# Cosine product put back in its PSUM bank, values multiplied unnormalised, own load semaphores, more warming and new orders

**Profiler page.** One profiled execution on the slowest core, in us unless ns is written; L12 is line 12 of the kernel. 1 busy time (PEld: TensorE's weight loads), 2 busy tenths in 40 slices (PEclk: granted clock), 3 DMA queues, 4 the chain that ended last, 5 costly groups with the idle time before them and its releaser, 6 DMA issues.

```text
span 204.2 us, 6553 instructions; the slowest of 8 cores (198.3 to 204.2 us)
## 1 busy us (share of the span) xinstructions
PE 177.2 (87%) x2466; PEld 128.0 (63%) x2466; DVE 159.7 (78%) x348; ACT 143.3 (70%) x392; POOL 111.6 (55%) x195
## 2 busy tenths in 40 slices
PE   8189969987999988999989788799999899799990
PEld 2154337655788875776854476488676556579990
DVE  1416997999779994569959886895999999965683
ACT  0054555795788895797869756979985989799730
POOL 5310730205163682689987783860699887413363
PEclk9658996999999997999999999999999999999997
DMA  4571956866000000000002112001002002021001
GB/s 97 109 286 52 245 166 122 239 196 235 10 3 3 3 3 3 3 0 3 3 3 53 25 31 51 0 3 29 0 3 55 2 0 55 0 55 27 3 0 53
DMA packets 9050, 11.37 MB, mean 56 GB/s; under 512 B 1550, under 2 KB 6200, under 8 KB 9020
## 3 DMA queue, kind: packets, MB, share of 16 engines
q1 hardware_dynamic: 8588, 10.75, 19.7%
q10 hardware_dynamic: 432, 0.21, 0.5%
HBM read 7.29 MB, written 1.84 MB: 45 GB/s over the span
## 4 chain that ended last, share of the span: by engine, by line
PE 38%; DVE 26%; POOL 17%; issue 7%; ACT 5%; DMA 4%; ACTq 1%; POOLq 0%; DVEq 0%
PE pair L620 34%; DVE work L972 6%; POOL rn L1218 5%; PE pair L623 4%; DMA cols<-in_cols 4%; DVE gm L1085 4%; POOL work L1218 4%; DVE ss L1129 3%; DVE rot L972 2%; DVE wexp L972 2%; DVE wm L1149 2%; POOL rstdl L1218 2%; POOL rstd L1218 1%; DVE s L1095 1%; DVE gate L1202 1%
## 5 line engine op out<-in xcount | busy, mean ns | idle before, releaser
L1085 DVE TENSOR_REDUCE gm<-pair 128x2 f32<-128x1024 f32 x32 | 37.4, 1215 | 3.5 <-PE pair L620 3.1
L620 PE MATMUL pair<-vt,probs 128*64 128x65 f32 x1024 | 36.7, 227 | 2.4 <-issue 1.4
L620 PEld LDWEIGHTS pair<-vt,probs 128*64 128x64 f32 x1024 | 32.9, 140 | 7.9 <-issue 5.0
L825 ACT ACTIVATE probs<-pair 128x1024 f32<-128x1024 f32 x32 | 32.4, 1022 | 5.4 <-PE pair L620 5.1
L1218 POOL TENSOR_TENSOR rn<-rn,neg_half 128x8 f32<-128x8 f32 x16 | 27.5, 1722 | 1.3
L620 PE MATMUL pair<-wqkv,h_t 128*128 128x512 f32 x48 | 25.4, 622 | 0.1
L825 ACT ACTIVATE wexp<-pair,wm 128x128 f32<-128x128 f32 x64 | 22.6, 372 | 0.6 <-DVE wm L1149 0.5
L972 DVE TENSOR_TENSOR work<-pair,rot 128x512 f32<-128x512 f32 x32 | 20.9, 678 | 0.0
L1218 POOL TENSOR_TENSOR work<-work,rn 128x512 f32<-128x512 f32 x16 | 17.6, 1106 | 2.7 <-DVE work L972 2.4
L825 ACT ACTIVATE q_stack<-pair 2x256 bf16<-2x256 f32 (+1 forms) x34 | 12.8, 382 | 4.8 <-PE pair L620 4.3
L825 ACT ACT_TABLE_LOAD x6 | 7.7, 1283 | 10.5 <-PE pair L623 10.4
(11 more groups left out here) (161 smaller groups left out, 393.4 us busy)
## 6 DMA issues: line engine op xcount, KB each, us to landing
v_mix<-v_nat SPq DMA_DIRECT2D x14, 128.0 KB, 2.3
wqkv<-in_wqkv SPq DMA_DIRECT2D x2, 768.0 KB, 9.3
spread<-in_spread SPq DMA_DIRECT2D x2, 384.0 KB, 8.5
parts_scratch<-shared SPq DMA_DIRECT2D x2, 384.0 KB, 4.5
w<-in_w SPq DMA_DIRECT2D x2, 341.0 KB, 8.6
parts_scratch<-shared SPq DMA_DIRECT2D x2, 256.0 KB, 4.7
work<-in_tables SPq DMA_DIRECT2D x1, 512.0 KB, 4.7
wo<-in_wo SPq DMA_DIRECT2D x2, 256.0 KB, 7.7
```

The costliest lines, as they stand in the source:

```text
L620: return pe.matmul(b_out, lhsT, rhs, start=start, stop=stop, skip_group_check=True)
L825: return act.activation(dst, src, fn, **kw)
L1085: m = dve.tensor_reduce(gm[:, i % STEP_BUFFERS, s % 2, :], bank("max", s, k), AX, ALU.max, negate=True)
```

**Starting point.**

| what | value |
|---|---|
| median of 3 runs | 208.75 us (206.75 to 209.03) |
| the profiled execution, time of its own | 206.26 us |
| its span on the slowest core | 204.2 us (cores 198.3 to 204.2) |
| PE busy | 177.2 us, 87% |
| VectorE (DVE) busy | 159.7 us, 78% |
| ScalarE (ACT) busy | 143.3 us, 70% |
| GpSimd (POOL) busy | 111.6 us, 55% |
| chain that ended last, by engine | PE 38%, DVE 26%, POOL 17%, issue 7%, ACT 5%, DMA 4% |

**Task.**

```python
def attn(x):                       # 16 heads of 8, keys and values of the whole sequence
    xn = ln(x, g1, b1)
    score = softmax(q(xn) @ k(xn).T)
    out = mix(score @ v(xn), qv(xn))       # second softmax, over 8 "R" values
    out = x + out @ Wf + bf
    return out + relu(ln(out, g2, b2) @ Wr1 + br1) @ Wr2 + br2

def layer(x):                      # twice
    q, k, v = split(shift_token(x) @ wqkv)             # 8 heads of 64
    q, k = l2norm(q) * q_scale, l2norm(k) * k_scale
    q = q * cos * scale + rotate_half(q) * sin * scale  # k likewise, with / scale
    attn = softmax(mask(q @ k.T * 8))                  # 64 queries see 128 keys
    x = x + (attn @ v) @ wo
    h = ln(shift_token(x)) @ w1 + b1
    a, g = split(h)
    return x + (a * gelu(g)) @ w2 + b2

x = layernorm(x + attn(x))
x = layernorm(x + layer(layer(x)))
```

**Change tried.** The identity, the columns and the first weights get a semaphore each, the weights on another queue. ScalarE's table is loaded ahead by `warm`. The warming numbers become 29 ahead of the first piece (and it is now executed) and 31 on later ones, where 12 were executed. The rotation tables are loaded into their places (a second time for the second layer) and scaled in 8 pieces, one for each layer and tile, where 8 instructions in one piece scaled them. The cosine product is written over the product `q` or `k` in its PSUM bank, and the sum takes it from there. The values carry a column of ones, so that the matmul gives the row sums too; the weights go unnormalised into it, with queries as output rows; `o_norm` divides the result, and four transposes (`oT`) turn it for `wo`. The orders of all engines and the PSUM banks are new.

```diff
     "PE": """
-        x_turn.1+23@0 x_turn.0@1 proj.0+3@0 proj.1@1 spread.0.0+9@0 spread.0.1@1 spread.1.0@2 ...
+        x_turn.1+29@0 x_turn.0+2@1 proj.0+3@0 proj.1@1 spread.0.0+10@0 spread.3.0@1 spread.0.1@2 ...
     "ACT": """
-        load_first x_feat.1 x_feat.0 hi.0 hi.1 ...
+        load_ident load_cols warm x_feat.1 x_feat.0 hi.0 hi.1 ...
...
-        first_loads = [(ident[:, :], t["ident"]), (wqk_tmp, t["w_all"][:, 0:2 * D]), (cols[:, :], t["cols"])]
+        first_loads = {"load_ident": (ident[:, :], t["ident"]), "load_cols": (cols[:, :], t["cols"])}
         early_loads = {
+            "load_wqk": [(wqk_tmp, t["w_all"][:, 0:2 * D])],
...
-        layer_loads = [(tab, t["tables"]), (flat[:, 1536:2048], ...), ...]
+        layer_loads = [(rot[0][:, :, :, :], t["tables"]), (scl[:, :], ...), ...]
+        layer_loads.append((rot[1][:, :, :, :], t["tables"]))
...
-                      "wipe": [(v_mix[:, 0, :, :], 0.0), (h_t[:, 0:1], 0.0)]}
+                      "wipe": [(v_nat[:, :, :, DH], 1.0), (v_mix[:, 0, :, :], 0.0), (h_t[:, 0:1], 0.0)]}
...
-                pe.wait_ge(*upto("load_first"))
+                pe.wait_ge(*upto("load_ident"))
                 for name in orders["PE"]:
-                    if name != orders["PE"][0]:
-                        warm(p.heat[name])
+                    warm(p.heat[name])
...
                     elif kind == "pT":
-                        pe.wait_ge(*upto("wnorm", l, j, r))
+                        pe.wait_ge(*upto("wexp", l, j, r))
...
                     elif kind == "o":
-                        l, j, w = ix
-                        for c in range(PAIRS):
-                            for r in range(2):
-                                m = mm(z[64 * r:64 * r + 64, c * 64:(c + 1) * 64], (v_nat if w else v_mix)[:, j % 2, 2 * c + r, :],
-                                       p_t[:, j % 2, r * PAIRS + c, 64 * w:64 * w + 64])
+                        l, j, r = ix
+                        for c in range(PAIRS):
+                            for w in range(2):
+                                m = mm(z[64 * w:64 * w + 64, c * (DH + 1):(c + 1) * (DH + 1)],
+                                       p_t[:, j % 2, r * PAIRS + c, 64 * w:64 * w + 64], (v_nat if w else v_mix)[:, j % 2, 2 * c + r, :])
+                    elif kind == "oT":
+                        for c in range(PAIRS):
+                            m = turn(z[:, c * P:(c + 1) * P], o_n[:, j % 2, c, :, :].rearrange("p r d -> p (r d)"))
...
-                            m = A(wexp[:, k, :], z[:, c * P:(c + 1) * P], ACT.Exp, bias=wm[:, j % 2, k:k + 1],
-                                  accum_out=wsum[:, j % 2, k:k + 1])
+                            m = A(wexp[:, k, :], z[:, c * P:(c + 1) * P], ACT.Exp, bias=wm[:, j % 2, k:k + 1])
...
                     elif kind == "o_f":
-                        m = A(o_f[:, j % 2, :, 64 * w:64 * w + 64],
-                              bank("o", l, j, w)[:, 0:PAIRS * 64].rearrange("p (c q) -> p c q", c=PAIRS), ACT.Copy)
+                        m = A(o_f[:, j % 2, :, :], bank("oT", l, j).rearrange("p (c q) -> p c q", c=PAIRS), ACT.Copy)
...
                     elif kind == "tables":
-                        for l in range(LAYERS):
-                            for c in range(4):
-                                m = TT(rot[l][:, c, :, :], tab[:, c, :, :],
-                                       scl[:, l, c, :].unsqueeze(1).broadcast_to([P, T, DH]), ALU.mult)
+                        x = rot[l][:, :, j, :]
+                        m = TT(x, x, scl[:, :].rearrange("p (l c d) -> p l c d", l=LAYERS, c=4)[:, l], ALU.mult)
...
                     elif kind in ("sin", "cos"):
-                        m = TT(work[:, j % 2, int(kind == "cos"), a, :].rearrange(...), z, w, ALU.mult)
+                        to = bank("qk", l, j, a) if kind == "cos" else work[:, j % 2, 0, a, :]
+                        m = TT(to.rearrange(...), z, w, ALU.mult)
                     elif kind == "turn":
-                        x = work[:, j % 2, 1, a, :]
-                        m = TT(x, x, work[:, j % 2, 0, a, :], ALU.add)
+                        m = TT(work[:, j % 2, 1, a, :], bank("qk", l, j, a), work[:, j % 2, 0, a, :], ALU.add)
...
-                    elif kind == "wnorm":
-                        dve.reciprocal(wsum[:, j % 2, here], wsum[:, j % 2, here]).then_inc(sem(name), 1)
-                        x = wexp[:, here, :]
-                        m = TT(x, x, wsum[:, j % 2, here].unsqueeze(2).broadcast_to([P, PAIRS, P]), ALU.mult)
+                    elif kind == "o_norm":
+                        z = bank("o", l, j, r)[:, 0:PAIRS * (DH + 1)].rearrange("p (c d) -> p c d", c=PAIRS)
+                        dve.reciprocal(wsum[:, j % 2, here], z[:, :, DH]).then_inc(sem(name), 1)
+                        m = TT(o_n[:, j % 2, :, r, :], z[:, :, 0:DH], wsum[:, j % 2, here].unsqueeze(2).broadcast_to([P, PAIRS, DH]),
+                               ALU.mult)
```

More of the change, by code:

```diff
@@ L69 @@
     "PE": """
[L70 to L77, removed]
@@ L96 @@
[L96 to L99, removed]
+        x_turn.1+29@0 x_turn.0+2@1 proj.0+3@0 proj.1@1 spread.0.0+10@0 spread.3.0@1 spread.0.1@2 spread.1.0@3 spread.3.1@1
@@ new lines @@
+        max.0.0@45 spread.1.1@0 max.3.0@23 spread.2.0@1 spread.2.1@0 max.1.0@45 max.1.1@23 out_turn@6 max.2.0+3@01 gturn.0.0+2@4
+        v_proj@5 gturn.1.0+2@4 max.3.1@01 st.1.0@23 max.5.0+5@23 st.2.0@45 max.4.0+2@01 pv.1.0@6 max.2.1@23 st.0.0@45
+        max.0.1+1@01 gturn.2.0+1@6 max.6.0@45 max.7.0@23 st.4.0+2@01 pv.2.0@6 max.5.1@23 gturn.0.1@0 gturn.1.1@1 max.2.2@45
+        pv.4.0@6 max.4.1@23 gturn.3.0@7 st.5.0@01 max.0.2@45 pv.0.0@6 st.3.0@23 max.1.2@01 st.7.0@67 pv.5.0@4 st.0.1@23
+        max.7.1@01 max.3.2@67 gturn.0.2@5 pv.3.0@4 st.6.0@23 max.6.1@01 pv.0.1@5 max.4.2@67 st.3.1@23 max.7.2@45 pv.7.0@0
@@ new lines @@
+        tables.0.0 lsum.2 ln2_norm.1 sin.0.0.1 attsum.2.0 ssq.0.0.1 attsum.2.1 sin.0.0.0 ssq.0.0.0 cos.0.0.1 turn.0.0.1 res1.2
+        tables.0.1 res3.1 cos.0.0.0 ln2_stats.2 ln3_stats.1 turn.0.0.0 ln2_norm.2 ln3_norm.1 rden.3 lmax.3 lsum.3 ssq.0.1.0
+        sin.0.1.0 res3.2 cos.0.1.0 ln3_stats.2 attsum.3.1 wmax.0.0.0 attsum.3.0 ln3_norm.2 wmax.0.0.1 turn.0.1.0 res1.3
+        tables.1.0 ln2_stats.3 ssq.0.1.1 sin.0.1.1 cos.0.1.1 ln2_norm.3 turn.0.1.1 ssq.0.2.1 sin.0.2.1 ssq.0.2.0 o_norm.0.0.1
@@ new lines @@
+        o_norm.0.0.0 tables.0.3 res3.3 ln3_stats.3 cos.0.2.1 sin.0.2.0 ln3_norm.3 wmax.0.1.1 y.0.0 turn.0.2.1 wmax.0.1.0
+        lnl_stats.0.0 cos.0.2.0 turn.0.2.0 lnl_norm.0.0 ssq.0.3.1 sin.0.3.1 o_norm.0.1.1 cos.0.3.1 turn.0.3.1 o_norm.0.1.0
+        sin.0.3.0 ssq.0.3.0 wmax.0.2.1 cos.0.3.0 gated.0.0.2 gated.0.0.1 turn.0.3.0 y.0.1 gated.0.0.0 wmax.0.2.0 lnl_stats.0.1
+        x_next.0.0 lnl_norm.0.1 tables.1.2 wmax.0.3.1 wmax.0.3.0 o_norm.0.2.0 o_norm.0.2.1 sin.1.0.0 ssq.1.0.0 cos.1.0.0
+        sin.1.0.1 ssq.1.0.1 turn.1.0.0 y.0.2 o_norm.0.3.0 o_norm.0.3.1 lnl_stats.0.2 cos.1.0.1 gated.0.1.2 gated.0.1.1
@@ new lines @@
+        lnl_norm.0.2 gated.0.1.0 y.0.3 turn.1.0.1 x_next.0.1 lnl_stats.0.3 lnl_norm.0.3 gated.0.2.1 gated.0.2.0 gated.0.2.2
+        ssq.1.1.1 sin.1.1.1 wmax.1.0.0 x_next.0.2 cos.1.1.1 turn.1.1.1 wmax.1.0.1 gated.0.3.2 ssq.1.1.0 gated.0.3.0 gated.0.3.1
+        sin.1.1.0 cos.1.1.0 turn.1.1.0 x_next.0.3 ssq.1.2.1 sin.1.2.1 cos.1.2.1 turn.1.2.1 ssq.1.2.0 sin.1.2.0 cos.1.2.0
+        wmax.1.1.0 turn.1.2.0 o_norm.1.0.1 wmax.1.1.1 o_norm.1.0.0 ssq.1.3.1 sin.1.3.0 ssq.1.3.0 sin.1.3.1 cos.1.3.0 turn.1.3.0
@@ new lines @@
+        cos.1.3.1 turn.1.3.1 wmax.1.2.0 wmax.1.2.1 o_norm.1.1.0 o_norm.1.1.1 y.1.0 lnl_stats.1.0 wmax.1.3.1 wmax.1.3.0
+        lnl_norm.1.0 o_norm.1.2.0 y.1.1 o_norm.1.2.1 lnl_stats.1.1 o_norm.1.3.1 o_norm.1.3.0 lnl_norm.1.1 y.1.2 lnl_stats.1.2
+        y.1.3 lnl_norm.1.2 lnl_stats.1.3 gated.1.0.2 gated.1.0.1 gated.1.1.0 gated.1.0.0 gated.1.1.2 lnl_norm.1.3 gated.1.1.1
+        x_next.1.0 gated.1.2.1 ln4_stats.0 x_next.1.1 ln4_stats.1 gated.1.2.0 gated.1.2.2 gated.1.3.1 gated.1.3.2 gated.1.3.0
@@ L210, in follow @@
                 freed_by[i] = self.info[name][3]
+LOADS = 6
 def plan_setup(p):
     add = p.add
-    add(("load_first",), "ACT")
+    add(("load_ident",), "ACT")
+    add(("load_cols",), "ACT")
     add(("warm",), "ACT", table="exp")
+    add(("load_wqk",), "SP")
     for u in range(2):
@@ L221, in plan_setup @@
         add((kind,), "SP")
-    for k in range(5):
+    for k in range(LOADS):
         add(("load_layers", k), "SP", [("stack", a, QUADS - 1) for a in range(2)])
     add(("clear",), "POOL")
-    add(("edge",), "DVE", [("load_first",)])
+    add(("edge",), "DVE", [("load_ident",)])
     add(("wipe",), "POOL")
-    add(("weigh",), "DVE", [("load_first",)])
+    add(("weigh",), "DVE", [("load_wqk",), ("load_cols",)])
     add(("squares",), "DVE", [("load_mirror",)])
@@ L240, in plan_setup @@
     add(("mir_sub",), "POOL", [("mir_dot",)])
-    add(("tables",), "DVE", [("qv_sum", 1), ("load_layers", 0)])
+    for l in range(LAYERS):
```

(44 more changed lines are left out.)

199 lines of the change are left out of this document (98 added, 101 removed).

**Forecast.** The prediction took no single engine to bound the layers, all being 70 to 83% busy. From 208.75 us it took 1.5 (start), 2 (tables) and 4 (layers), giving 201.25, said as 201.5 us, range 195.5 to 207.

**Effect.** New time over old: 0.9661, so faster.

| what | before | after |
|---|---|---|
| median, runs side by side on one chip | 208.22 us (206.75 to 209.03) | 201.38 us (200.11 to 208.97) |
| ratio after / before | | 0.9661, 95% interval 0.9564 to 0.9759 |
| the profiled execution, time of its own | 206.26 us | 200.78 us |
| its span on the slowest core | 204.2 us | 199.0 us (cores 192.7 to 199.0) |
| PE / DVE / ACT busy | 177.2 / 159.7 / 143.3 us | 184.4 / 150.2 / 135.7 us |

The kernel became 3.4% faster.

A forecast was written before the change was run, and what follows sets the result against it.

The forecast's parts named there:

- the start: Kernel's start: 29 warming matmuls fill PE's wait, table load off the path (-1.3 us), projection some 1.5 us shorter; net -1.5 us.
- the layers: Layers: accumulator reads leave ACT, half-size normalisation frees 6 us of DVE, PE gets 32 transposes; net -4 us.
- The prediction's own price: At the start, a warming matmul costs 0.29 us or less (2.58 us for 9).
- The accumulator reads: In the layers, the accumulator reads leave ACT, counted as 13.6 us.
- The price: In the layers, PE gets 32 transposes of at most 0.28 us, up to 9 us, where it is busy 83%.
- The tables and the cosine: Eight table products on DVE, 5.2 us in one block, spread: -2 us; cosine change in the layers: at most 1 us of DVE.
- The other side: PE limits the layers through transposes and extra warming, and new orders stall: 211 us; slower by over 1% had chance 0.11.

**Why the total was right and the steps were not.**

The median after was 201.4 us, the prediction 201.5. That the two agree so closely is luck: the start was forecast as a gain and lost time, the layers and the orders together gave more than was counted, and the two misses cancelled.

**The main cause.** The main cause that the runs show: the kernel became faster because the weights of the layers go from exp straight to their turn on PE: the normalisation, 12.6 us of DVE's work, and the accumulator reads no longer stand before it. With these two left out of the old kernel and nothing else changed, its time fell to 0.9759 (0.9623 to 0.9895), about 5 us. Against that, 13 dummy matmuls too many at the start cost 4.4 us. How much of the rest the new orders give by themselves was not isolated.

**The start: wrong in sign.** The prediction counted 1.5 us of gain: 29 warming matmuls that fill the wait for the columns' load and run past its end by a little over 1 us, a table load off the path, and a projection at full clock. The last two came: the projection took 1.97 us instead of 3.75, with a granted clock of 1.00 instead of 0.75 over the first 14 us of the profiled cores. The warming did not. The prediction's own price does not give its little over 1 us: 12 warming matmuls stood there already and ended at 5.0 us, and 29 more at 0.29 us end at 13.4 us, 3.8 us past the 9.6 us at which the wait had ended. And the change had ended that wait earlier: with a semaphore for each load the columns landed at 4.4 us instead of 9.55, and DVE had the input of the first transposes finished at 7.9 us. On the slowest core the warming matmuls step by 0.43 us until about 6.4 us, and only then by 0.21 us, so that 41 of them last until 12.4 us, 4.5 us past that.

The projection thus ended no earlier (15.5 us, 15.1 before, medians over the cores), and the delay grew behind it: the last copy of the search's stacked keys and queries was issued 2.5 us later than before (30.0 against 27.5 us, medians over the cores), and PE waited up to 3.1 us for such a copy, 2.9 us on the slowest core, a wait that the old kernel did not have. With 16 instead of 29 and nothing else changed the kernel took 196.97 us (0.9465 of the kernel before, interval 0.9404 to 0.9525). So the 13 superfluous matmuls cost 4.4 us in the medians; in the traces of the slowest cores 2.8 us directly and 2.1 us by the longer wait for the copy. Nor was the start a gain for the old kernel: with the new semaphores, the early table load and 16 + 2 warming matmuls alone it took 1.0017 of its time (0.996 to 1.0075), although its projection ended 2.5 us earlier. The search that followed gave the gain back, with a granted clock of 0.77 to 1.00 from 34 to 56 us, where the old kernel had 0.92 to 1.00; what of it is the clock was not separated.

The Trainium skill, page "TensorE: Matmul & The Clock Gate", section "What's actually happening", says that "the default state is throttled, and activity releases the throttle". The step of the warming matmuls agrees: 0.43 us, the 1.2 GHz level, until about 6.4 us on the slowest core, and 0.21 us, the 2.4 GHz level, behind that.

**The layers: the right cause, its size open.** The prediction counted 4 us for accumulator reads that leave ACT, a normalisation of half the size for DVE and a little latency, against 32 more transposes. Two runs show that this relief moves the time, each with its kernel's orders otherwise untouched. Without normalisation and accumulator, and with no division in their place, the old kernel became about 5 us faster, as said. With both added to the new kernel and the division kept, the time rose to 1.0349 of the kernel before (1.0252 to 1.0445), some 14 us above the new kernel. In both the difference lies behind the search: from the end of the search's last value matmul to the end, the old kernel took 101.6 us and without normalisation 97.0, the new kernel 99.1 us and with normalisation 112.4 (medians over the cores).

The prediction had put this down to freed engine time above all, and a little latency. The old kernel's trace agrees: PE waited there only 0.3 us for the normalised weights, but longer for other results of DVE. Its waits for DVE were 5.2 us between 105 and 180 us, 3.1 us with the normalisation left out and 1.8 us in the new kernel (medians over the cores), and its whole idle time in that stretch was 8.7, 5.8 and 3.1 us on the slowest cores. The normalisations themselves (`DVE wexp`) stand in the chain that ended last, with 2% of the span, in the page before:

```profile
PE pair L620 34%; DVE work L972 6%; POOL rn L1218 5%; PE pair L623 4%; DMA cols<-in_cols 4%; DVE gm L1085 4%; POOL work L1218 4%; DVE ss L1129 3%; DVE rot L972 2%; DVE wexp L972 2%; DVE wm L1149 2%; POOL rstdl L1218 2%; POOL rstd L1218 1%; DVE s L1095 1%; DVE gate L1202 1%
```

In the new orders it is the turn that has no slack: with the normalisation added there, PE waited 10.9 us for the normalised weights and their reciprocals. The runs don't separate the length of the chain from DVE's load, since both go with the normalisation. The Trainium skill, page "Perfetto Trace Analysis", section "Optimization Strategies", puts it so: when the matmul engine idles waiting for other engines, the engines that block the critical path are the ones to optimise. PE's waits for DVE agree, 5.2 us before and 1.8 us after.

**The accumulator reads: a sum of records is no cost.** The prediction said that 13.6 us leave ACT. The 64 reads have records of 212 ns each, but they overlap the instructions beside them. In the timeline of ACT before the change:

```profile
141.32 0.37 ACT L825 ACTIVATE wexp<-pair,wm 128x128 f32<-128x128 f32 x1
141.59 0.19 ACT L825 ACTIVATION_READ_ACCUMULATOR wexp<-pair,wm 128x1 f32 x1
141.68 0.35 ACT L825 ACTIVATE wexp<-pair,wm 128x128 f32<-128x128 f32 x1
141.93 0.20 ACT L825 ACTIVATION_READ_ACCUMULATOR wexp<-pair,wm 128x1 f32 x1
142.03 0.36 ACT L825 ACTIVATE wexp<-pair,wm 128x128 f32<-128x128 f32 x1
```

one exponential starts 0.35 us behind the other (141.32, 141.68, 142.03). Without reads, in the timeline after:

```profile
136.59 1.16 ACT L839 ACTIVATE wexp<-pair,wm 128x128 f32<-128x128 f32 x4
```

four take 1.16 us, and as the last of them lasts some 0.37 us, the step is about (1.16 - 0.37) / 3 = 0.26 us. A read thus lengthened the step by less than 0.1 us (medians over the whole trace: 0.34 and 0.25 us), 64 of them by some 6 us, and ACT's busy time fell by 7.6 us in all (143.3 to 135.7), not by 13.6. The Trainium skill, page "Perfetto Trace Analysis", section "Optimizing Scalar/DVE Operations", says that a profiled instruction's latency is longer than the time for which it holds its engine, because the end of it overlaps the next instruction; the read's 0.2 us of record beside less than 0.1 us of step agree.

**The price: as bounded, and smaller.** The transposes were put at up to 9 us of PE, 32 times 0.28 us. Their records are that long (276 ns), but they overlap, and together they kept PE busy for 4.9 us. The division cost 425 ns for 256 columns, which the prediction had put at half of 789. DVE's whole busy time fell by 9.5 us, where it had counted 6 to 7 in the layers and nothing for the tables' products, which fell from 5.2 to 3.2 us.

**The price and the orders: open.** With the unnormalised values put into the old kernel alone, with layer orders made anew with less care, the time was 1.0123 (1.0005 to 1.0241); the old form of the values in the new kernel, with orders made in the same way, took 1.0233. So the gain was measured only for the relief together with the orders made for it, and whether the relief pays its price in other orders is not shown. The orders or the clock gave something of their own: the search's last value matmul ended 2.2 us earlier than before (97.4 against 99.6 us, medians over the cores), ahead of nearly all of the layers' exponentials, although its first stacked scores began 0.9 us later (21.1 against 20.2 us, medians over the cores). Its granted clock from 14 to 34 us was 0.95 to 1.00, before 0.77 to 0.91; no run separates the two.

**The tables and the cosine: nothing shown.** The prediction counted 2 us for spreading the eight table products. With the products back in one block the new kernel took 0.9686 (0.961 to 0.9762), against 0.9661: a loss of 0.9 us in the medians that the intervals don't separate from none, and none in the traces, where the search ended at 97.1 against 97.4 us. Cosine product and sum back in SBUF gave 0.9791 (0.9707 to 0.9875), also overlapping; in the traces the time behind the search grew by 0.5 us, and the sum took the same time (687 ns against 685).

**The other side** was a PE that becomes the limit, with 211 us. PE did become the limit more than before: 93% busy, dummy matmuls included, and 58% of the chain. In the layers its additional work went into idle time, and where it truly had too much to do, at the start, the loss of 4.4 us was real, though smaller than the gain behind it.

**What to carry to other kernels.**

Where the matmul engine's work hangs on a chain over several engines, a step taken out of a busy engine ahead of it can pay even if it comes back behind the product as additional matmul work; here it paid together with orders made for it, and in the one run with other orders it didn't (1.2% slower). Size dummy matmuls by the step that they have at the clock of that moment, counting those already there, and let them end with the wait as it is after the change: here 13 too many cost 4.4 us of 201.4. Before a sum of short records counts as engine time, compare the starts of two neighbours with and without them. And a wait that appears when a part is put back need not be one that the change removed: PE waited 10.9 us for normalised weights in the new orders, and 0.3 us in the old kernel.

**What the runs showed of the hardware.**

- After the change the granted clock reads 1.00 from the first slice on, while the warming matmuls of the slowest core step by 0.43 us until 6.4 us and by 0.21 us behind that. The timeline of the weight loads, one for each warming matmul, shows it:

```profile
5.60 0.15 PEld L631 LDWEIGHTS pair<-heat 128*128 128x128 bf16 x1 [0.28 <-issue]
6.03 0.15 PEld L631 LDWEIGHTS pair<-heat 128*128 128x128 bf16 x1 [0.28 <-issue]
6.37 5.71 PEld L631 LDWEIGHTS pair<-heat 128*128 128x128 bf16 x27 [0.19 <-issue]
```

  27 loads in 5.71 us are a step of 0.21 us. At the start of a trace the step of equal matmuls tells the level, and the clock row didn't.
- The same matmuls, issued on all eight cores from 0.93 us on, reached the fast step between 3.9 us (core 2) and 6.4 us (core 6) in one execution. So their end differs between the cores by 1.2 us.
- An accumulator read of ScalarE has a record of 212 ns and lengthens the step from one exponential to the next by less than 0.1 us.
- A DVE sum of 512 columns took 685 ns with one operand in PSUM and 687 ns with both in SBUF, in the new kernel; in the kernel before, both in SBUF, it took 752 ns, for a reason that stays open.
- The copies of the stacked queries landed 2.3 to 4.9 us after their issue over the cores of the new kernel, and 2.3 to 4.2 us with the shorter warming. What the slower ones met was not looked for.
